# Float32 queries, keys and output projection, weight splits moved into the patch stage, and value products one group later in a vision tower with a mixture-of-experts layer

## The chip, the cores and the metric

The kernel runs on one core of one Trainium2 chip. The metric is the device time of one execution, in microseconds (us). The engines are TensorE (PE, with its weight loads as PEld), VectorE (DVE), ScalarE (ACT), GpSimd (POOL) and SyncE (SP, which here only issues transfers). Each runs its own instruction list in order and waits on semaphores where a line says so.

## The reference, cut to what matters

```python
patches = patchify(images, 16)                     # 32 images, 36 tokens each: 1152 tokens of 768
h = patches @ W_proj.T + b_proj + pos_emb          # 256 features
n = layernorm(h)
q, k, v = heads(n @ Wq.T) * d**-0.5, heads(n @ Wk.T), heads(n @ Wv.T)      # 16 heads of 16
s = q @ k.T                                        # inside each image
attn = where(causal, 1 + s + 0.5 * s * s, 0)
o = (attn @ v) / (sum(attn) + 1e-6)
h = h + merge(o) @ Wo.T
x = layernorm(h)
scores = softmax(x @ gate_w.T); top 2 of 8 experts # weights comb
h = h + sum_e comb_e * (silu(x @ w1[e]) * (x @ w3[e])) @ w2[e] + shared_ffn(x)
```

The products that feed the top-2 choice need nearly float32 precision. The kernel gets it in two ways: a float32 matmul, or three float16 matmuls of operands that are split into a high and a low half (hi·hi, hi·lo, lo·hi).

## The kernel before, in words

**Patch stage.** The 1152 tokens are 9 tiles T of 128. For each tile TensorE makes six float32 matmuls (`mm`, L917), VectorE adds them to position plus bias (`patch_res`, L577) and makes the layer norm: statistics (L581, L585), ScalarE's square root (L411), a reciprocal (L589) and the normalised tile `xh1` (`ln_apply`, L593). TensorE turns it (`xt`, L926), ScalarE writes its high half (`x_hi`, L406) and VectorE its low half (`x_lo`, L598). GpSimd adds the bias to three tiles of positions at a time (L358), after `bias_in` and `pos_in`, which come through ScalarE's transfer queue behind the patch weights (L393 to L397). The nine patch tiles come through SyncE's queue (L271), and behind them the first three pieces of expert weights. The attention weights are split during tiles 4 to 7 (`w_hi` L402, `w_lo` L572).

**Expert splits.** Each of the eight experts has six pieces of weights (704 or 768 columns; I call them chunks). A chunk lands in one of three stage buffers (SyncE, L219), ScalarE writes its high half (`expert_hi`, L232), VectorE its low half (`expert_lo`, L236). The load of chunk n waits until chunk n-3 has been split. Experts 0 to 5 (36 chunks) are split around the attention.

**Attention.** The 32 images go in 11 groups g of three (108 tokens). For one group, in order of dependence: `project` on TensorE makes queries and keys (24 float16 matmuls into bank 0) and values (6 into bank 1, L905 to L907); ScalarE evicts queries twice (even and odd heads) and keys (`qk_hi`, L433 to L435), and the values (`v_ev`, L426); VectorE writes the low halves (`qk_lo`, L624); TensorE makes the scores (L966), ScalarE squares them in four parts (`squares`, L442), VectorE masks them in four parts (`masked`, L637); TensorE multiplies by the values (`values`, L982); ScalarE copies the result out (`o_evict`, L454); TensorE turns it by query (`by_query`, L991); VectorE divides by the row sums (`o_norm`: L643, L645, L647); TensorE turns it back (`turn_o`, L997); ScalarE and VectorE write its two halves (`oT_hi` L448, `oT_lo` L630). `attend(g)` on each engine is one step of the written order: TensorE does scores(g), by_query(g-1), project(g+1), values(g), turn_o(g-1).

**Behind it.** Nine tiles of output projection (`oproj`, three float16 passes), second layer norm, turning and gate logits; then routing, the shared feed-forward, GpSimd's scatter of the tokens (L377) and 25 blocks of expert work.

## Time and profile before

| | us |
|---|---|
| median of 3 runs | 388.79 |
| lowest, highest | 384.36, 389.58 |
| the profiled execution | 385.3 |
| its span, first to last instruction | 383.6 |

| engine | busy us | share of the span |
|---|---|---|
| PE | 313.9 | 82% |
| DVE | 220.0 | 57% |
| ACT | 161.5 | 42% |
| POOL | 77.9 | 20% |

The mean granted clock of TensorE over the span is 0.914. The page's chain of waits gives PE 51%, DVE 19%, DMA 11%, POOL 5% of the span. A busy share is an average over stages with different limits, so the rows below are cut by stage: patches to about 46 us, attention to 131.5, output projection and gate to 154.4, routing and shared feed-forward to about 208, expert blocks to the end.

### The profile page before, as it was taken

The numbers are of one execution on the slowest core, as the hardware profiler recorded it, in microseconds if no ns is written. First come the engines' busy times: TensorE is split into PE (matmuls) and PEld (weight loads), VectorE is DVE, ScalarE is ACT, GpSimd is POOL, SyncE is SP. The second block draws the span as 40 slices with busy tenths as digits, with TensorE's granted clock in tenths as the row PEclk, the third lists the DMA queues.
The fourth block names the chain that finished last, engine by engine and source line by source line (L and its number), as shares of the span: only waits on it lengthen the run. The fifth ranks groups of instructions, "written<-read, shape, count | busy, mean of one in ns | idle before, by whom it ended". The sixth has DMA issues, their size and how long they took to land.

```text
span 383.6 us, 8358 instructions
## 1 busy us (share of the span) xinstructions
PE 313.9 (82%) x2716; PEld 236.1 (62%) x2717; DVE 220.0 (57%) x538; ACT 161.5 (42%) x383; POOL 77.9 (20%) x129
## 2 busy tenths in 40 slices
PE   4399677687676676897837999999999999999982
PEld 3278466576555466574523677777777777777751
DVE  0257768999999598896721444444344444444440
ACT  0113378978989354454411333323232332323220
POOL 5500010100110000057700112213131221313131
PEclk9879868998999786899866999999999999999997
DMA  7940046766665220338950122322313232221212
GB/s 255 393 163 2 1 158 211 227 218 202 188 223 159 73 82 3 113 110 254 292 91 28 29 41 41 41 41 30 52 27 43 39 41 41 37 45 27 29 14 27
DMA packets 27762, 39.24 MB, mean 102 GB/s; under 512 B 5984, under 2 KB 20192, under 8 KB 27616
## 3 DMA queue, kind: packets, MB, share of 16 engines
q1 hardware_dynamic: 19696, 25.42, 22.7%
q0 software_dynamic: 5456, 9.25, 11.8%
q10 hardware_dynamic: 2592, 4.33, 3.1%
q8 instruction: 11, 0.18, 0.2%
q14 instruction: 7, 0.06, 0.1%
HBM read 28.57 MB, written 10.42 MB: 102 GB/s over the span
## 4 chain that ended last, share of the span: by engine, by line
PE 51%; DVE 19%; DMA 11%; POOL 5%; issue 5%; ACT 4%; SPq 1%; ACTq 1%; POOLq 0%; DVEq 0%
PE bank L905 14%; PE bank L907 13%; PE bank L906 13%; DMA stage<-in_L_ffn_w 5%; PE bank L1133 5%; POOL slots_x L377 5%; DVE experts L236 3%; DMA hres<-in_pos 3%; PE bank L917 2%; DVE experts L637 2%; DVE stats L581 2%; PE bank L1098 1%; DVE experts L624 1%; DVE hres L577 1%; DMA slots_x<-xh,slot 1%
## 5 line engine op out<-in xcount | busy, mean ns | idle before, releaser
L905 PE MATMUL bank<-experts,fw 128*128 x350 | 104.8, 299 | 3.7 <-DVE fw L873 1.9
L906 PE MATMUL bank<-experts,fw 128*128 x350 | 104.4, 298 | 0.0
L907 PE MATMUL bank<-experts,fw 128*128 x350 | 104.3, 298 | 0.0
L387 POOL DMA_INDIRECT out<-fw,meta x25 | 38.8, 1553 | 149.1 <-DVE fw L864 149.1
L856 DVE SCALAR_TENSOR_TENSOR fw<-bank,fw 128x352 f32<-128x352 f32 x50 | 26.2, 524 | 51.9 <-ACT fw L550 51.9
L550 ACT ACTIVATE fw<-bank 128x352 f32<-128x352 f32 x50 | 23.1, 463 | 62.1 <-PE bank L907 62.1
L905 PEld LDWEIGHTS bank<-experts,fw 128*128 128x128 f16 x350 | 34.4, 98 | 20.7 <-issue 10.0
L907 PEld LDWEIGHTS bank<-experts,fw 128*128 128x128 f16 x350 | 34.4, 98 | 12.5
L906 PEld LDWEIGHTS bank<-experts,fw 128*128 128x128 f16 x350 | 34.4, 98 | 11.3
L555 ACT ACTIVATE fw<-bank 128x512 f16<-128x512 f32 x25 | 14.9, 597 | 57.8 <-PE bank L1133 57.8
L917 PE MATMUL bank<-experts 128*128 128x256 f32 x108 | 29.0, 427 | 5.2 <-DMA experts<-in_w_proj 5.2
L377 POOL DMA_INDIRECT slots_x<-xh,slot x18 | 20.0, 1109 | 59.8 <-DVE slot L787 54.7
L236 DVE SCALAR_TENSOR_TENSOR experts<-stage,experts 128x704 f16<-128x704 f32 (+3 forms) x32 | 28.6, 900 | 5.2 <-ACT experts L232 5.2
L232 ACT ACTIVATE experts<-stage 128x704 f16<-128x704 f32 (+3 forms) x32 | 26.0, 815 | 8.0 <-DMA stage<-in_L_ffn_w 7.9
L869 DVE SCALAR_TENSOR_TENSOR fw<-bank,fw 128x512 f16<-128x512 f32 x25 | 17.3, 691 | 20.4 <-ACT fw L555 20.4
L864 DVE TENSOR_SCALAR fw<-bank,wts 128x256 f32<-128x256 f32 x25 | 12.1, 483 | 28.2 <-PE bank L907 25.6
L917 PEld LDWEIGHTS bank<-experts 128*128 128x128 f32 x108 | 22.8, 219 | 8.7 <-issue 4.8
L442 ACT ACTIVATE experts<-bank,one 108x432 f32<-108x432 f32 x44 | 23.8, 638 | 1.6 <-PE bank L966 1.6
L637 DVE SCALAR_TENSOR_TENSOR experts<-experts,amask 108x432 f32<-108x432 f32 x44 | 23.7, 599 | 1.1 <-ACT experts L442 1.1
L369 POOL DMA_DIRECT2D slots_x<-xh x9 | 6.9, 771 | 83.7 <-PE bank L966 83.7
L1133 PE MATMUL bank<-ident,fw 128*128 128x128 f32 x150 | 21.9, 282 | 0.9 <-DVE fw L856 0.9
L577 DVE SCALAR_TENSOR_TENSOR hres<-bank,hres 128x256 f32<-128x256 f32 x18 | 7.4, 412 | 20.5 <-POOL hres L358 15.3
(179 smaller groups left out, 586.4 us busy)
## 6 DMA issues: line engine op xcount, KB each, us to landing
stage<-in_L_ffn_w SPq DMA_DIRECT2D x24, 352.0 KB, 3.7
experts<-in_patches SPq DMA_DIRECT2D x9, 384.0 KB, 10.4
fw<-slots_x SPq DMA_DIRECT2D x25, 128.0 KB, 2.1
slots_x<-xh POOLq DMA_DIRECT2D x8, 397.5 KB, 4.8
stage<-in_L_ffn_w SPq DMA_DIRECT2D x8, 384.0 KB, 3.7
xh<-in_L_ffn_w SPq DMA_DIRECT2D x6, 352.0 KB, 3.6
xh<-in_L_ffn_w SPq DMA_DIRECT2D x6, 256.0 KB, 2.8
hres<-in_pos ACTq DMA_DIRECT2D x3, 384.0 KB, 11.5
```

The lines of the kernel that those rows point to most:

```text
L232: nc.scalar.activation(dst, staged(c, late)[:, 0:size], ACT.Copy, scale=WS).then_inc(s("w_hi"), 1)
L236: nc.vector.scalar_tensor_tensor(dst, staged(c, late)[:, 0:size], WS, hi, ALU.mult, ALU.subtract).then_inc(s("w_lo"), 1)
L377: pool.indirect_dma_start(slots_x, bass.IndirectOffsetOnAxis(slot[:, k, T:T + 1], 0), xh2[:, T, :], None).then_inc(s("scat"), 16)
L387: pool.indirect_dma_start(acc, bass.IndirectOffsetOnAxis(meta[:, b, E:E + 1].bitcast(I32), 0), ysb[:, b % 2, :], None, compute_op=ALU.add) ...
L442: nc.scalar.activation(probs[0:GT, a, 4 * r:4 * r + 4, :], bank[2 + r][0:GT, 0:4 * GT].rearrange("p (h q) -> p h q", h=4), ACT.Square, bia ...
L637: v.scalar_tensor_tensor(pr, pr, 1.0, amask[0:GT, :].unsqueeze(1).to_broadcast([GT, 4, GT]), ALU.add, ALU.mult).then_inc(s("a_rdy"), 1)
L856: ins = v.scalar_tensor_tensor(hid[:, i * HALF:(i + 1) * HALF], bank[2 * i + 1][:, 0:HALF], 1 / (XS * WS), gate[:, i * HALF:(i + 1) * HALF ...
L905: t.matmul(psum, stat(0), lo, start=first, stop=False)
L906: t.matmul(psum, stat(0), hi, start=False, stop=False)
L907: return t.matmul(psum, stat(1), hi, start=False, stop=last)
L917: ins = t.matmul(bank[4 + T % 2][:, 0:D], px[:, T, k * P:(k + 1) * P], wproj_in[:, k * D:(k + 1) * D], start=k == 0, stop=k == PDC - 1)
L1133: ins = t.transpose(bank[4 + k // 4][0:m, (k % 4) * P:(k % 4 + 1) * P], hid[:, k * P:k * P + m], ident[:, :])
```

## The change

The transfers of the positions move from ScalarE's queue into SyncE's, behind patch tiles 1, 4 and 7. `xh1` and the bias move to another buffer. Chunks 0 to 5 are split during tiles 3 to 8, chunks 6 to 8 just ahead of the first group, and the other 27 inside the groups in the numbers of `IN_GROUP`; none is left for behind the attention. Queries and keys are written once, in float32, and the scores are 8 float32 matmuls in place of 24 float16 ones. The output projection is one float32 pass over a float32 `oT`. VectorE evicts the values. `values(g-1)` stands in TensorE's step of group g, behind `turn_o(g-2)` and ahead of `project(g+1)`. The term 1e-6 comes from an extra row of ones and of 2e-6, so the addition L643 goes. The loops over groups on ScalarE and VectorE are unrolled.

```diff
+EARLY = [(e, c) for e in range(6) for c in range(6)]
+BEFORE = 9
+IN_GROUP = (3, 2, 3, 2, 3, 2, 3, 2, 3, 2, 2)
...
                 sp.dma_start(px[:, T, :], x[T]).then_inc(s(f"px_in{T}"), 16)
+                if T % 3 == 1:
+                    i = T // 3
+                    sp.dma_start(hres[:, 3 * i:3 * i + 3, :], pos_rows[:, 3 * i:3 * i + 3, :]).then_inc(s(f"pos_in{i}"), 16)
...
+            pool.wait_ge(s("pb_add"), 3)
+            nc.gpsimd.memset(probs[96:P, :, :, :], 1.0).then_inc(s("probs_z"), 1)
...
# ScalarE, patch loop
-                if 4 <= T < 8:
-                    w_hi(T - 4)
+                if 3 <= T < 6:
+                    w_hi(T - 3)
                 if T + 1 < TILES:
                     std_dev(T + 1, "")
+                if 3 <= T < TILES:
+                    expert_hi(act, *EARLY[T - 3])
...
# ScalarE, one group
+            def attend(g, chunks):
+                squares(g, g % 2)
+                if g >= 1:
+                    o_evict(g - 1)
+                if g < GROUPS - 1:
+                    qk_ev(g + 1, (g + 1) % 2)
+                for e, c in chunks:
                     expert_hi(act, e, c)
...
# VectorE, patch loop
+                if 3 <= T < 6:
+                    w_lo(T - 3)
+                if T >= 3:
+                    expert_lo(dve, *EARLY[T - 3])
...
# VectorE, one group
+            def attend(g, chunks):
+                if g >= 2:
+                    oT_ev(g - 2, GT)
+                masked(g, g % 2)
+                for e, c in chunks:
                     expert_lo(dve, e, c)
+                if g < GROUPS - 1:
+                    v_ev(g + 1, (g + 1) % 2)
+                if g >= 1:
+                    o_norm(g - 1, (g - 1) % 2)
...
# TensorE
+                for c in range(DC):
+                    for r in range(4):
+                        rows = slice(32 * r, 32 * r + 32)
+
+                        ins = t.matmul(bank[2 + r][0:GT, 2 * c * GT:2 * (c + 1) * GT], qk[rows, a, 4 + c, :],
+                                       qk[rows, a, c:c + 3:2, :], start=True, stop=True)
...
                 scores(g, a)
+                if start >= 2:
+                    turn_o(g - 2, a)
                 if start >= 1:
-                    by_query(g - 1, start >= 2)
+                    values(g - 1, 1 - a)
                 if start < GROUPS - 1:
                     project(g + 1, 1 - a)
-                values(g, a)
                 if start >= 1:
-                    turn_o(g - 1, 1 - a)
+                    by_query(g - 1)
...
                 for k in range(DC):
-                    ins = passes(bank[OP[T % 4]][:, 0:D], lambda h: oT[:, h, k, tokens(T)],
-                                 wT[:, 0, 3, k * D:(k + 1) * D], wT[:, 1, 3, k * D:(k + 1) * D], k == 0, k == DC - 1)
+                    ins = t.matmul(bank[OP[T % 4]][:, 0:D], oT[:, k, tokens(T)], w_in[:, 3, k * D:(k + 1) * D],
+                                   start=k == 0, stop=k == DC - 1)
```

The order of instructions at three places. VectorE in the patch loop, tile 4 before (L572 is `w_lo`, then the next tile's residual and statistics):

```order
L589 RECIPROCAL rstd<-std 128x1 [waits sd]
L593 TENSOR_SCALAR experts<-hres,mv,rstd 128x256 [waits rs]
L598 SCALAR_TENSOR_TENSOR xa<-bank,xa 128x2x128 [waits x_hi]
L572 SCALAR_TENSOR_TENSOR fw<-experts,fw 128x512 [waits fw_hi]
L577 SCALAR_TENSOR_TENSOR hres<-bank,hres 128x256 [waits h_mm]
L581 BN_STATS stats<-hres 128x6 [waits h_res]
L585 BN_AGGR mv<-stats 128x2 [waits st]
```

and the same loop in the changed kernel (L556 is `w_lo`, L237 `expert_lo`):

```order
L561 SCALAR_TENSOR_TENSOR hres<-bank,hres 128x256 [waits h_mm]
L565 BN_STATS stats<-hres 128x6 [waits h_res]
L569 BN_AGGR mv<-stats 128x2 [waits st]
L556 SCALAR_TENSOR_TENSOR fw<-experts,fw 128x512 [waits fw_hi]
L237 SCALAR_TENSOR_TENSOR experts<-stage,experts 128x704 [waits w_hi]
L573 RECIPROCAL rstd<-std 128x1 [waits sd]
L577 TENSOR_SCALAR ob<-hres,mv,rstd 128x256 [waits rs]
L582 SCALAR_TENSOR_TENSOR xa<-bank,xa 128x2x128 [waits x_hi]
```

The split of a chunk now stands between the statistics of the next tile and its reciprocal. ScalarE's list has the square root of that tile ahead of the chunk's high half. Next, VectorE in group 2, before:

```order
L630 SCALAR_TENSOR_TENSOR ob<-bank,ob 128x2x108 [waits oT_hi]
L637 SCALAR_TENSOR_TENSOR experts<-experts,amask 108x432 [waits sq] x4
L643 TENSOR_SCALAR zz<-bank 108x16 [waits o_turn]
L645 RECIPROCAL rz<-zz 108x16 [waits o_z]
L647 TENSOR_TENSOR experts<-bank,rz 108x256 [waits o_r]
L236 SCALAR_TENSOR_TENSOR experts<-stage,experts 128x768 [waits w_hi]
L624 SCALAR_TENSOR_TENSOR experts<-bank,even,experts 128x216 [waits qk_hi]
```

and in the changed kernel (L614 is `oT_ev`, L620 `masked`, L609 `v_ev`, L626 and L628 `o_norm`):

```order
L614 COPY ob<-bank 128x2x108 [waits oT_mm]
L620 SCALAR_TENSOR_TENSOR experts<-experts,amask 108x432 [waits sq] x4
L237 SCALAR_TENSOR_TENSOR experts<-xh,experts 128x704 [waits w_hi]
L237 SCALAR_TENSOR_TENSOR experts<-stage,experts 128x704 [waits w_hi]
L237 SCALAR_TENSOR_TENSOR experts<-stage,experts 128x768 [waits w_hi]
L609 TENSOR_SCALAR experts<-bank 108x16x16 [waits o_mm,v_mm]
L626 RECIPROCAL rz<-bank 108x16 [waits o_turn]
L628 TENSOR_TENSOR experts<-bank,rz 108x256 [waits o_r]
```

The division has moved from right behind the masks to the end of the group, behind all its splits. TensorE in the changed kernel, group 2 (L936 scores, L966 `turn_o`, L951 `values`, L878 the first matmul of `project`, L960 `by_query`):

```order
L936 MATMUL bank<-experts 108x216 [waits sq,qk_ev]
L936 MATMUL bank<-experts 108x216 x7
L966 MATMUL bank<-ident,experts 128x108 [waits o_n]
L966 MATMUL bank<-ident,experts 128x108
L951 MATMUL bank<-experts 32x108 [waits a_rdy,v_ev,o_raw]
L951 MATMUL bank<-experts 32x108 x15
L878 MATMUL bank<-xa,fw 128x108
...
L960 MATMUL bank<-ident,experts 108x128 [waits oT_s,o_raw]
L960 MATMUL bank<-ident,experts 108x128 x3
```

`turn_o`, which waits for the division (`o_n`), used to be the last item of a step; it now stands ahead of the values and the next projection.

## Rows read from the trace of the kernel before

**Rows 1.** Busy time by stage: length, PE, PEld, DVE, ACT, POOL, granted clock, DMA

```profile
52.50:131.50 79.00, 55.67 (x966) 46.14 (x960) 71.23 (x149) 65.63 (x138) 7.47 (x10) 0.91 0.62 192
```

**Rows 2.** Chain that ended last, front: start us, us, what

```profile
3.08 10.23 DMA hres<-in_pos
...
15.29 0.44 DVE hres L577
...
18.30 1.71 DVE experts L593
```

**Rows 3.** Line L395, the transfer of the bias, issued at 2.24 us

```profile
DMA to landing us min/median/max: 9.1/9.1/9.1
```

**Rows 4.** Timeline of POOL (start us, us, engine line op): a memset

```profile
19.09 0.76 POOL L360 MEMSET xh<- 128x795 f32 x1
```

**Rows 5.** Timeline of the patch stage, VectorE and ScalarE, one tile

```profile
37.42 0.18 DVE L585 BATCH_NORM_AGGREGATE mv<-stats 128x2 f32<-128x6 f32 x1
...
37.84 0.36 ACT L406 ACTIVATE xa<-bank 128x256 f16<-128x256 f32 x1
37.96 0.16 DVE L589 RECIPROCAL rstd<-std 128x1 f32<-128x1 f32 x1 [0.36 <-ACT std L411]
...
38.82 0.68 DVE L572 SCALAR_TENSOR_TENSOR fw<-experts,fw 128x512 f16<-128x512 f32 x1
...
39.42 0.42 DVE L577 SCALAR_TENSOR_TENSOR hres<-bank,hres 128x256 f32<-128x256 f32 x1
...
40.34 0.18 DVE L585 BATCH_NORM_AGGREGATE mv<-stats 128x2 f32<-128x6 f32 x1
```

**Rows 6.** Timeline of VectorE, attention: two low halves in a row

```profile
94.77 0.89 DVE L236 SCALAR_TENSOR_TENSOR experts<-xh,experts 128x704 f32 x1
95.58 0.88 DVE L236 SCALAR_TENSOR_TENSOR experts<-stage,experts 128x704 f32 x1
```

**Rows 7.** Chain that ended last: the load released by the second of them

```profile
97.42 4.01 DMA stage<-in_L_ffn_w
```

**Rows 8.** Timelines of DVE, PE and ACT, one group of the attention

```profile
82.34 2.15 DVE L637 SCALAR_TENSOR_TENSOR experts<-experts,amask 108x432 f32<-108x432 f32 x4
83.03 0.21 PE L905 MATMUL bank<-xa,fw 128*128 x1
84.37 0.44 ACT L433 ACTIVATE experts<-bank,even 128x216 f16<-128x216 f32 x1
84.62 0.25 DVE L645 RECIPROCAL rz<-zz 108x16 f32<-108x16 f32 x1
84.91 0.42 DVE L647 TENSOR_TENSOR experts<-bank,rz 108x256 f32<-108x256 f32 x1
84.92 0.97 PE L982 MATMUL bank<-experts 108*32 108x108 f32 x32
85.26 0.39 ACT L426 ACTIVATE experts<-bank 108x256 f32<-108x256 f32 x1
85.82 0.40 PE L997 MATMUL bank<-ident,experts 108*128 108x108 f32 x2
87.24 1.00 PE L966 MATMUL bank<-experts 32*108 32x216 f16 x24 [1.01 <-DVE experts L624]
```

**Rows 9.** Timeline of PE, first output projections, two tiles

```profile
131.53 0.40 PE L905 MATMUL bank<-fw,ob 128*128 128x256 f16 x1 [0.72 <-DVE ob L630]
...
132.78 0.42 PE L905 MATMUL bank<-fw,ob 128*128 128x256 f16 x1
```

**Rows 10.** Busy time of a stretch at the lower clock, columns as rows 1

```profile
75.18:78.60 3.42, 3.42 (x31) 3.36 (x32) 3.35 (x8) 2.04 (x5) 0.00 (x0) 0.50 0.82 303
```

**Rows 11.** Timelines of PE and ACT: projection and values at the lower clock

```profile
75.89 0.30 PE L905 MATMUL bank<-xa,fw 128*128 x1
...
78.29 0.44 ACT L433 ACTIVATE experts<-bank,even 128x216 f16<-128x216 f32 x1 [1.38 <-PE bank L907]
...
124.93 2.00 PE L982 MATMUL bank<-experts 108*32 108x108 f32 x32
```

More of the change, by code:

```diff
@@ L450, in o_evict @@
             def o_evict(g):
                 act.wait_ge(s("o_mm"), g + 1)
[L452 removed]
+                if g:
                     act.wait_ge(s("o_turn"), g)
                 nc.scalar.copy(oraw, bank[6][:, 0:4 * GT].rearrange("p (i q) -> p i q", i=4)).then_inc(s("o_raw"), 1)
[L456 to L471 removed]
@@ L485, in _ @@
+            qk_ev(0, 0)
+            x_hi(TILES - 1)
+            for e, c in EARLY[6:BEFORE]:
+                expert_hi(act, e, c)
+            act.wait_ge(s("probs_z"), 1)
+            n = BEFORE
+            for g in range(GROUPS):
+                attend(g, EARLY[n:n + IN_GROUP[g]])
+                n += IN_GROUP[g]
+            assert n == len(EARLY)
             o_evict(GROUPS - 1)
-            oT_hi(GROUPS - 2, GT)
-            oT_hi(GROUPS - 1, TOK - GT * (GROUPS - 1))
-            for c in range(4, 6):
-                expert_hi(act, 5, c)
@@ L956, in scores @@
             def scores(g, a):
-                pe.wait_ge(s("qk_lo"), g + 1)
-                for pair in ((0, 1), (2, 3)):
-                    for c in range(DC):
-                        for key, query in ((0, 1), (0, 0), (1, 0)):
-                            for r in pair:
-                                rows = slice(32 * r, 32 * r + 32)
-                                ins = t.matmul(bank[2 + r][0:GT, 2 * c * GT:2 * (c + 1) * GT],
-                                               qk[rows, a, key, 4 + c, :], qk[rows, a, query, c:c + 3:2, :],
-                                               start=(key, query) == (0, 1), stop=key == 1)
-                                if c == DC - 1 and key == 1:
-                                    ins.then_inc(s("s_mm"), 1)
+                pe.wait_ge(s("qk_ev"), g + 1)
+                if not (isinstance(g, int) and g == 0):
+                    pe.wait_ge(s("sq"), 4 * g)
+                for c in range(DC):
[3 more added lines that the diff above has]
+                                       qk[rows, a, c:c + 3:2, :], start=True, stop=True)
+                        if c == DC - 1:
+                            ins.then_inc(s("s_mm"), 1)
             def values(g, a):
@@ L1019, in _ @@
             attend(10, 0)
-            by_query(GROUPS - 1, True)
+            turn_o(GROUPS - 2, 1)
+            values(GROUPS - 1, 0)
+            by_query(GROUPS - 1)
             turn_o(GROUPS - 1, 0)
-            pe.wait_ge(s("oT_lo"), GROUPS)
+            pe.wait_ge(s("oT_s"), GROUPS)
+            pe.wait_ge(s("gate_in"), 16)
             def oproj(T):
```

172 lines of the change are left out of this document (56 added, 116 removed).

## The prediction

> **What bounds the kernel now.** I read the busy time by stage first. In the 79.0 us of the attention (first squaring to first output projection) VectorE is busy 71.2, ScalarE 65.6, TensorE 55.7, at a mean granted clock of 0.91 [rows 1]: a group takes 7.2 us and VectorE is nearly the limit. The chain of waits shows the front: the positions land at 13.3 us, and VectorE starts at 15.29 behind GpSimd's bias addition [rows 2]. Then I took link durations from the timelines. Every stage after the attention follows from its end in order, so I carry a shift there through to the end unchanged. The profiled execution took 385.3; the median of the runs is 388.79, 0.9% more. The sum is made against 385.3.
>
> **Front.** The positions leave ScalarE's queue, but the bias addition also waits for the bias, which stays behind the patch weights: issued at 2.24, landing 9.1 later, 11.3 [rows 3]. So VectorE starts at 11.3 + 2.0 = 13.3 in place of 15.3, a gain of 2.0 (bounds: 0 if the bias is late, 4 if it lands two earlier). Further, one normalisation took 1.71 us [rows 2] while GpSimd worked, about 1.3 of it waiting; on the new times tile 0 misses that, and TensorE idles less before tile 2. I count 3.7 us of lead at the statistics of tile 4.
>
> **Splits in the patch stage.** Now a tile takes 40.34 - 37.42 = 2.92 [rows 5]. ScalarE is free 0.42 after the statistics start, the high half takes 0.80, so the low half starts at 1.25; its pitch is 0.81 [rows 6]. The rest of the tile is 2.92 less 0.54 (statistics to reciprocal) less 0.60 (`w_lo`) [rows 5] = 1.78. New period 1.25 + 0.80 + 1.78 = 3.83, for four tiles: 4 x 0.91 = +3.6. The lead is gone: the statistics of tile 8 come at the same time as before. Its normalisation comes 1.4 later, but `project(0)` no longer waits for tile 8.
>
> **Before the first group.** A stage buffer is filled again about 5.0 us after its low half: 95.58 + 0.88 = 96.46 to 97.42 + 4.01 = 101.43 [rows 6, 7]. Chunk 5 is split by 47.0, so chunk 8 lands at 52.0, its high half ends at 52.8 and the first squaring follows, against 52.5 before: +0.2, though six more chunks are done.
>
> GpSimd gets a new memset of 3456 columns; at 795 columns in 0.76 us [rows 4] that is 3.3 us, at about 18.6 to 21.9, where the normalisation of tile 1 falls. The 1.71 us row [rows 2] shows that a normalisation can be held by GpSimd. I take +0.5 (0 to 2). The Trainium skill, SBUF — State Buffer, "Who interferes with whom", says that GpSimd and a VectorE operation in a two-port mode exclude each other for a whole instruction. By it the normalisation would wait for the entire memset and the sum would be about 1 us higher; the long row agrees.
>
> **The groups: a new loop.** VectorE sheds the low halves of queries, keys and output and half a chunk per group and gains v_ev: masks 2.15, chunks 2.05, v_ev 0.34, division 0.71, copy 0.3, so 5.5 busy. But the new order closes a loop of one group. The division o_norm(g-1) is the last item of VectorE's group; turn_o(g-1) waits for it, and values(g) and project(g+2) stand behind it on TensorE; the eviction of those queries stands on ScalarE ahead of the group's high halves; the low halves wait for these; v_ev and o_norm(g) stand behind them. Links, at full clock [rows 8]:
> - turn_o 0.25; values 85.82 - 84.92 = 0.90; projection to eviction 84.37 - 83.03 = 1.34: 2.5
> - eviction of queries and keys 85.26 - 84.37 = 0.89; first high half 0.84 with its signal: 4.2
> - low halves at 0.82: 2.46 for three, 1.64 for two; v_ev 0.34; division 85.33 - 84.62 = 0.71
>
> That is 7.8 us with three chunks and 7.0 with two, 7.4 on average, with 2.5 chunks; the old groups took 7.2 with three. The masks (2.15 [rows 8]) end 3.0 us into the loop, 1.2 before the first high half, so they are hidden, and stage buffers refilled in 5.0 us come 1 us in time. Eight turns: 4 x 7.8 + 4 x 7.0 = 59.2.
>
> Ahead of them, groups 0 and 1 are slowed by refills (chunk 11 lands 5.0 us after the low half of chunk 8, which ends at 53.7): from the first squaring to o_norm(0) 14.0. Behind them: 0.95 until the last masks, 2.15 masks, two splits 1.7, division 0.7, turn 0.25, values 0.95, copy and turn by query 1.3, division and turn 1.1, last copy 0.3: 9.4. Sum 82.6 against 79.0: **+3.6**.
>
> **The clock.** In each turn TensorE now works about 4.5 us in one piece, then waits 2.9 for the division; before, it waited about 1 (1.01 in the last of [rows 8]). At the lower level (0.50) [rows 10] the piece costs more: the projection 78.29 - 75.89 = 2.40 against 1.34, values 2.00 against 0.97 [rows 8, 11], with the turn 2.3 per turn of the loop, now on the path. Bounds: 0 (never) and 8 x 2.3 = 18. Between them I take five of eight turns with half of it each, **+6**, because such stretches follow idle pieces and these are twice as long; +1 more in the tail.
>
> **Scores.** 8 float32 matmuls of 216 columns, two passes each: 16 passes of 0.18 us are 2.9 in sequence. The 24 old ones are 2.2 in sequence and took 1.00 [rows 8], so row groups overlap; with four at once I take 0.9. They run while VectorE splits, at no cost. With the gate clock they matter (rival C).
>
 The first result comes 0.4 later; four tiles stand ahead of the first turned tile, so it is late by 1.8, of which I take 0.9 as VectorE's stall; VectorE loses two chunks whose place a wait for ScalarE partly fills, -0.7. Sum +0.6. The link over ScalarE that goes is already out of the tail. Unrolled lists and the extra 0.5 us issues on SyncE cost nothing: both queues run far ahead.
>
> **Sum.** 0.2 + 0.5 + 3.6 + 7 + 0.6 = +11.9: 385.3 + 11.9 = 397. The median stood higher than the profiled run, so I give **398**.
>
> **Rivals.**
> - **A, the clock stays up** (27%). The loop is 7.4 and nothing else: 385.3 + 4.9 = 390, no change. For it: 0.91 in the stage now [rows 1], with waits already. Against: waits of 2.9.
> - **B, not slower but faster: VectorE's busy time sets the groups** (10%). If the loop does not close as I read it, groups run at 5.5: 11 x 5.5 + 7 for the tail = 67.5 against 79: 385.3 - 11.5 + 1.3 = 375. It decides at a period below 6.0, where the sum falls under -2%. Against it stand the order rows; for it, that VectorE's work per group really falls from near 7 to 5.5.
> - **C, the scores do not overlap** (8%): 2.9 us in place of 0.9, TensorE waits only 0.9 per turn and the clock stays up. The loop does not lengthen at the upper level: 390 as in A. The Trainium skill, TensorE: Matmul & The Clock Gate, "Part 3: Packing small matmuls", says that four row groups run at once, 3.07 times as fast; by it C falls away. That float32 does so no row here shows.
> - **D, the lower level in every turn** (9%): 385.3 + 4.9 + 18 = 408.
> - **E, the front lands early** (8%): bias and positions at 9 us and no memset stall, with the clock as in A: 390 - 3 = 387.
> - The forecast, 392 to 403, has the remaining 38%.
>
> **Numbers.** A measurement here can tell about 2% (7.7 us) from no change, so slower begins at 393 on the profiled scale. Slower: nine tenths of the forecast and D, 0.43. Same: the rest of the forecast, A, C and most of E, 0.46. Faster: B and a little of E, 0.11. The likeliest single case is still the forecast. The range leaves out B and most of D: 385 to 407.
>
> **What would show it.** The same statistics row of tile 8 near 43 us, and tiles 3.8 apart; first squaring near 53; divisions 7.8 and 7.0 us apart (more with the lower clock), TensorE's turn right behind each, VectorE idle 1 to 2 us between the last mask and the first low half; granted clock near 0.75 in the groups; first output projection at 135 to 143. I am wrong if divisions are under 6.5 apart, if ScalarE's high halves run ahead of the evictions, or if VectorE has no idle before the splits.

## The result, and the profile after

The changed kernel takes 398.88 us (median of four runs, 396.04 to 400.42), the kernel before 386.84 in the same set of runs (384.36 to 389.58): the ratio is 1.030, 95% interval 1.020 to 1.041. It is slower by about 12 us; the lower end of the interval stands just at 2%. The profiled execution took 400.42, the longest of its four, with a span of 398.7; the span before is 383.6, so +15.1 in the two traces, more than in the medians. The steps below are measured in the two traces and so add up to 15.1.

Busy time by stage of the changed kernel: length, then PE, PEld, DVE, ACT, POOL, granted clock, DMA share, GB/s. The stages are first squaring to first division, eight turns of the group loop (from the end of one division to the end of the ninth), and from there to the first output projection.

```profile
51.72:65.37 13.65, 8.11 (x104) 6.16 (x103) 10.88 (x18) 12.12 (x25) 1.56 (x2) 0.86 0.72 202
65.37:134.09 68.72, 47.81 (x672) 40.17 (x672) 44.16 (x85) 42.63 (x85) 4.92 (x7) 0.83 0.48 145
134.09:146.10 12.01, 7.29 (x79) 4.84 (x79) 6.25 (x14) 2.91 (x5) 0.00 (x0) 0.50 0.36 109
```

The attention (first squaring to first output projection) was 79.0 us at a clock of 0.91 with VectorE busy 71.2 [rows 1]. It is now 13.65 + 68.72 + 12.01 = 94.4, and VectorE is busy only 61.3 of it. The work was taken off VectorE as planned, and the stage became 15.4 us longer: no engine bounds it any more. The first squaring itself comes at 51.72 in place of 52.54 (-0.8), and from the first output projection to the gate's first reduction it takes 169.48 - 146.10 = 23.4 in place of 22.8 (+0.5). Behind that the two traces run equally long (229.2 each). 15.4 - 0.8 + 0.5 is the whole difference. Two of these parts vary from trace to trace where the code is the same: in the changed kernel and the five variants below that do not touch the patch stage, the first squaring comes between 51.37 and 52.53, and the stretch behind the gate, which no variant changes, takes 227.0 to 230.7. So the -0.8 is hardly more than this spread; the 15.4 is far above it.

The waits of TensorE and VectorE over the whole span say who waits: the engine and line that wait, for what, us in total, times, longest.

```profile
PE bank L966 <- DVE experts L628: 26.5, 11, 3.3
...
DVE experts L237 <- ACT experts L233: 34.2, 25, 3.0
DVE ob L614 <- PE bank L966: 6.3, 11, 0.7
```

L966 is turn_o, L628 the division of o_norm, L237 a low half, L233 a high half, L614 the copy of the turned output. TensorE waits 26.5 us for the division, eleven times; VectorE waits 34.2 for high halves (part of it in later stages) and 6.3 for the turn. In the eight turns alone it is 21.6 for TensorE, and for VectorE 20.1 and 4.2. They wait for each other in a ring, and one turn of it, at the upper clock, can be followed row by row (timelines of VectorE, TensorE and ScalarE, in order of time; a row with x2 or more stands for that many instructions):

```profile
100.38 0.42 DVE L628 TENSOR_TENSOR experts<-bank,rz 108x256 f32<-108x256 f32 x1
100.86 0.41 PE L966 MATMUL bank<-ident,experts 108*128 108x108 f32 x2 [2.41 <-DVE experts L628]
101.20 0.97 PE L951 MATMUL bank<-experts 109*32 109x108 f32 x32
...
101.61 2.15 DVE L620 SCALAR_TENSOR_TENSOR experts<-experts,amask 108x432 f32<-108x432 f32 x4
...
103.45 0.44 ACT L435 ACTIVATE experts<-bank,even 128x216 f32<-128x216 f32 x1 [0.69 <-PE bank L880]
...
104.35 1.48 ACT L233 ACTIVATE experts<-stage 128x704 f16<-128x704 f32 x2
104.60 1.00 PE L936 MATMUL bank<-experts 32*108 32x216 f32 x16
105.18 1.69 DVE L237 SCALAR_TENSOR_TENSOR experts<-stage,experts 128x704 f16<-128x704 f32 x2 [1.42 <-ACT experts L233]
...
106.79 0.89 DVE L237 SCALAR_TENSOR_TENSOR experts<-xh,experts 128x704 f16<-128x704 f32 x1
107.59 0.42 DVE L609 TENSOR_SCALAR experts<-bank 108x256 f32<-108x256 f32 x1
...
108.21 0.42 DVE L628 TENSOR_TENSOR experts<-bank,rz 108x256 f32<-108x256 f32 x1
108.69 0.41 PE L966 MATMUL bank<-ident,experts 108*128 108x108 f32 x2 [3.09 <-DVE experts L628]
```

From the division's end at 100.80, each link up to the start of the next: turn, values and projection, until the first eviction at 103.45 (+2.65); evictions, until the first high half at 104.35 (+0.90); that one, until the first low half at 105.18 (+0.83); three low halves, until the value eviction at 107.59 (+2.41); value eviction, reciprocal and division, until the division's end at 108.63 (+1.04). That is 7.83 us. The masks (2.15, from 101.61) are long done when the first low half may start, and VectorE shows the hole of 1.42 ahead of it. The 16 score records of 1.00 us stand beside the low halves and ahead of TensorE's wait of 3.09.

### The profile page after: what moved, and what is told of

It reads as the page before. It is cut to its first block, busy times and chain, and to the rows that moved or that the text cites. A ratio compares the mean times of both kernels' runs of the same rounds, so it can differ in the third digit from the quotient of the medians.

```text
span 398.7 us, 7936 instructions
## 1 busy us (share of the span) xinstructions
PE 325.4 (82%) x2610; PEld 243.7 (61%) x2611; DVE 211.9 (53%) x504; ACT 155.9 (39%) x360; POOL 81.8 (21%) x133
## 4 chain that ended last, share of the span: by engine, by line
PE 58%; DVE 16%; ACT 8%; DMA 7%; POOL 5%; issue 4%; POOLq 0%; ACTq 0%; SPq 0%; DVEq 0%
PE bank L878 15%; PE bank L880 14%; PE bank L879 13%; DVE experts L237 6%; PE bank L1110 5%; POOL slots_x L385 5%; PE bank L951 3%; ACT experts L233 3%; DMA ob<-in_L_tok_b_proj 2%; PE bank L890 2%; DMA stage<-in_L_ffn_w 2%; PE bank L1007 2%; PE bank L1075 1%; PE bank L966 1%; DVE experts L628 1%
## 5 line engine op out<-in xcount | busy, mean ns | idle before, releaser
L878 PE MATMUL bank<-experts,fw 128*128 x350 | 104.5, 299 | 3.6 <-DVE fw L846 1.9
L395 POOL DMA_INDIRECT out<-fw,meta x25 | 38.8, 1553 | 147.4 <-DVE fw L837 143.7
L829 DVE SCALAR_TENSOR_TENSOR fw<-bank,fw 128x352 f32<-128x352 f32 x50 | 26.2, 525 | 51.5 <-ACT fw L534 51.5
L878 PEld LDWEIGHTS bank<-experts,fw 128*128 128x128 f16 x350 | 34.4, 98 | 20.7 <-issue 10.1
L237 DVE SCALAR_TENSOR_TENSOR experts<-stage,experts 128x704 f16<-128x704 f32 (+1 forms) x32 | 28.5, 904 | 18.1 <-ACT experts L233 18.1
L890 PEld LDWEIGHTS bank<-experts 128*128 128x128 f32 x108 | 22.8, 219 | 9.0 <-issue 5.0
L233 ACT ACTIVATE experts<-stage 128x704 f16<-128x704 f32 (+1 forms) x32 | 25.2, 806 | 6.1 <-DMA stage<-in_L_ffn_w 6.1
L837 DVE TENSOR_SCALAR fw<-bank,wts 128x256 f32<-128x256 f32 x25 | 12.1, 484 | 28.2 <-PE bank L880 25.6
L966 PE MATMUL bank<-ident,experts 108*128 108x108 f32 x22 | 5.3, 331 | 26.5 <-DVE experts L628 26.5
L620 DVE SCALAR_TENSOR_TENSOR experts<-experts,amask 108x432 f32<-108x432 f32 x44 | 23.7, 601 | 0.0
```

Of the source, the lines that this page charges most:

```text
L233: nc.scalar.activation(dst, staged(c, late)[:, 0:size], ACT.Copy, scale=WS).then_inc(s("w_hi"), 1)
L237: nc.vector.scalar_tensor_tensor(dst, staged(c, late)[:, 0:size], WS, hi, ALU.mult, ALU.subtract).then_inc(s("w_lo"), 1)
L395: pool.indirect_dma_start(acc, bass.IndirectOffsetOnAxis(meta[:, b, E:E + 1].bitcast(I32), 0), ysb[:, b % 2, :], None, compute_op=ALU.add) ...
L620: v.scalar_tensor_tensor(pr, pr, 1.0, amask[0:GT, :].unsqueeze(1).to_broadcast([GT, 4, GT]), ALU.add, ALU.mult).then_inc(s("a_rdy"), 1)
L829: ins = v.scalar_tensor_tensor(hid[:, i * HALF:(i + 1) * HALF], bank[2 * i + 1][:, 0:HALF], 1 / (XS * WS), gate[:, i * HALF:(i + 1) * HALF ...
L878: t.matmul(psum, stat(0), lo, start=first, stop=False)
```

## The experiments

**The theory.** The changed kernel is slow because of one ring per group: the division is the last item of VectorE's group, and the turn, the values and the next projection stand behind it on TensorE; the eviction of these queries, the high halves, the low halves and the next division follow. At the upper clock a turn of the ring is 7.8 us with three chunks and 7.0 with two; on top of it, TensorE idles so long in each that it often works at the lower clock. The front's gain and the splits of the patch stage nearly cancel. **The rivals**: the float32 products cost the time; the early splits cost it; refilled stage buffers set the groups; the lower clock comes from elsewhere. Ratios are to the kernel before in the same set of runs, whose median was 386.0, 385.1 and 383.9 us in the three further sets. The kernel before differs by up to 3 us from set to set, so a difference in us to the changed kernel, whose runs are in the first set (386.84), is given twice where it matters: between the medians, and by the ratios (the difference of two ratios times 385).

### The ring opened at the division

```
                 masked(g, g % 2)
+                if g >= 1:
+                    o_norm(g - 1, (g - 1) % 2)
                 for e, c in chunks:
                     expert_lo(dve, e, c)
                 if g < GROUPS - 1:
                     v_ev(g + 1, (g + 1) % 2)
-                if g >= 1:
-                    o_norm(g - 1, (g - 1) % 2)
```

> The changed kernel with one edit on VectorE: the division o_norm(g-1) stands right behind the masks of group g, ahead of the low halves and the value eviction. Theory (the loop of one group, closed by the division standing last): the turn no longer waits for the low halves, so TensorE goes on right behind the masks, the divisions come 5.5 to 6.5 us apart (VectorE's own work 5.5) in place of the 8.6 of the changed kernel (68.7 us in eight turns), TensorE's idle ahead of the turn falls from 26.5 us under 8, and the time falls by 15 to 25 us, to 375 to 385. Rival 1 (the float32 products are the cost, not the order): the groups stay near 8.6 apart and the time within 3 us of the changed kernel. Rival 2 (refilled stage buffers set the groups): periods near 8, the idle moves from VectorE's wait for evictions to ScalarE's wait for chunks, gain under 5 us.

Measured: 374.77 us, 24.1 below the changed kernel (22 by the ratios), ratio 0.973 (0.966 to 0.980): this one move makes the change faster than the kernel before. Busy time of the eight turns and of the stretch behind them, same columns as above:

```profile
62.13:110.98 48.85, 41.15 (x680) 31.07 (x672) 43.50 (x86) 42.13 (x85) 5.68 (x8) 0.97 0.70 211
110.98:121.78 10.80, 6.09 (x78) 3.91 (x78) 7.95 (x16) 5.08 (x9) 0.00 (x0) 0.66 0.44 131
```

Eight turns take 48.85 in place of 68.72, 6.1 us each, with the same VectorE work (43.50 against 44.16) and a clock of 0.97. TensorE's wait for the division over the whole span is

```profile
PE bank L966 <- DVE experts L628: 1.9, 2, 1.1
```

in place of 26.5. The float32 products and the early splits are all still there, so neither of them is what makes the changed kernel slow. In the group around 86 us the same links are now unlinked (timelines of VectorE, TensorE and ScalarE):

```profile
86.66 0.42 DVE L628 TENSOR_TENSOR experts<-bank,rz 108x256 f32<-108x256 f32 x1
87.04 0.96 DVE L237 SCALAR_TENSOR_TENSOR experts<-stage,experts 128x768 f16<-128x768 f32 x1
87.34 0.41 PE L966 MATMUL bank<-ident,experts 108*128 108x108 f32 x2
88.10 0.84 ACT L233 ACTIVATE experts<-xh 128x768 f16<-128x768 f32 x1 [1.09 <-DMA xh<-in_L_ffn_w]
```

The low half starts right behind the division (87.04, as the division's row ends) instead of ahead of it, and the turn runs beside it. The last row shows what is late next: ScalarE waits 1.09 for a refilled stage buffer. So the refill rival is real, and not the first limit: in these eight turns ScalarE waits 5.9 us for refills and VectorE 4.7 for high halves, with VectorE itself busy 43.50 of 48.85.

### The ring opened at the projection

```
                 scores(g, a)
-                if start >= 2:
-                    turn_o(g - 2, a)
                 if start >= 1:
                     values(g - 1, 1 - a)
                 if start < GROUPS - 1:
                     project(g + 1, 1 - a)
+                if start >= 2:
+                    turn_o(g - 2, a)
```

(and the copy of the turned output behind the masks on VectorE)

> The changed kernel with the same loop opened at another link: on TensorE turn_o(g-2) stands behind values(g-1) and project(g+1), and its copy on VectorE stands behind the masks; the division stays last. Theory: what cost the time is that the projection stood behind the turn, so here the projection runs as soon as the masks of the group before are done, the high halves are ready when VectorE has done the masks, and the gain is 12 to 22 us, near that of the division moved forward. If the gain needs the division early (for example because the low halves are late by refills), this one gains under 5 us. Rival (float32 products): no change.

Measured: 379.55 us, 19.3 below the changed kernel (17 by the ratios), ratio 0.987 (0.979 to 0.994). The eight turns take 48.52 (from 65.36 to 113.88, 6.1 each) at a clock of 0.96, though the division is still the last item on VectorE. Cutting the ring at another link gives the same period; it was the ring, not the place of the division as such. The rest (4.8 above the kernel with the division moved) lies in the traces outside these turns: its first division ends 3.2 later (65.36 against 62.13), from first output projection to gate it takes 23.8 in place of 22.7, and the stretch behind the gate, where the code is the same, is 1.5 longer.

### The idle filled

```
                 scores(g, a)
+                if start >= 1:
+                    for _ in range(16):
+                        t.matmul(bank[0][:, 0:D], wT[:, 0, 0, 0:P], wT[:, 0, 1, 0:D], start=True, stop=True)
                 if start >= 2:
                     turn_o(g - 2, a)
```

> The changed kernel with 16 float16 matmuls of 256 columns added per group behind the scores, into a bank that nobody reads then (their results are used by nothing), where TensorE otherwise waits for the division: 16 x 0.107 = 1.7 us at the upper clock, 3.4 at the lower. Theory: the loop stays (7.8 and 7.0 us), and the lower clock is a cost of its own, caused by TensorE's idle in each group. If the added work keeps the clock up, the granted clock of the eight turns rises from 0.83 to over 0.95, the turns come 7.0 to 7.8 apart (59 to 61 us in place of 68.7) and the time falls by 7 to 10 us, to 389 to 393, though work was added. If the lower clock comes from elsewhere, the clock stays near 0.83 and the time is the same or up to 8 us longer, since where the clock is low the added 3.4 us outlast the wait of 2.9.

Measured: 389.78 us, 9.1 below the changed kernel (7.6 by the ratios) though 128 matmuls were added in the eight turns, ratio 1.010 (1.004 to 1.017). The turns and what lies behind them:

```profile
66.36:126.27 59.91, 51.96 (x800) 41.85 (x800) 44.16 (x85) 42.47 (x85) 4.92 (x7) 1.00 0.54 168
126.27:137.46 11.19, 5.91 (x78) 3.90 (x78) 6.15 (x13) 2.55 (x5) 0.00 (x0) 0.72 0.38 112
```

The clock is 1.00 throughout, and the divisions are 7.88, 7.14, 7.82, 7.20, 7.82, 7.09, 7.94 and 7.02 apart: the ring at the upper clock, alone. In the changed kernel they are 9.46, 8.17, 9.24, 8.56, 7.83, 7.89, 9.52 and 8.05 apart: seven of the eight turns pay for the lower clock, 0.8 to 1.6 each and 8.8 together. The lower of the two levels (0.50, 1.2 GHz) no longer occurs there. Since only TensorE's idle was changed, the lower clock in the groups comes from that idle. TensorE still waits for the division, 11.4 us in eleven waits. The ring and the clock are two separate costs: 60 of the 68.7 us are the ring, 8.8 the clock.

### The suspected float32 scores, twice

```
                         ins = t.matmul(bank[2 + r][0:GT, 2 * c * GT:2 * (c + 1) * GT], qk[rows, a, 4 + c, :],
                                        qk[rows, a, c:c + 3:2, :], start=True, stop=True)
+                        ins = t.matmul(bank[2 + r][0:GT, 2 * c * GT:2 * (c + 1) * GT], qk[rows, a, 4 + c, :],
+                                       qk[rows, a, c:c + 3:2, :], start=True, stop=True)
```

> The changed kernel with each of the eight float32 score matmuls issued twice (16 records of 1.00 us in all become 32, near 2.0 us at the upper clock). Theory: TensorE waits 1.4 to 3.3 us for the division right behind the scores, so the added 1.0 us per group is hidden; it also shortens the idle, so the lower clock comes less often: time from 2 us above to 5 us below the changed kernel (394 to 401). Rival (the float32 scores are on the path that makes the changed kernel slow): 8 to 11 us more, 407 to 410.

Measured: 392.96 us, 5.9 below the changed kernel, 1 us better than the theory's best, ratio 1.024 (1.018 to 1.030). By the ratios it is only 2.4 below, and the two intervals overlap, so the times alone do not show that it is faster; they do show that it is not 8 to 11 us slower, as it would be if the scores were on the path. The trace shows the rest. The eight turns take 61.46 at a clock of 0.94 (from 65.65 to 127.11), the wait for the division is down from 26.5 to

```profile
PE bank L968 <- DVE experts L628: 19.1, 11, 2.7
```

(L968 is turn_o there). The divisions are 7.88, 7.14, 8.61, 7.20, 7.82, 7.08, 8.71 and 7.02 apart: six of the eight are those of the filled kernel to 0.01, and only two still pay for the lower clock, 0.8 each. The added microsecond lies in TensorE's wait and shortens the idle that costs the clock. The float32 scores are not on the path.

### The float32 output projection, twice

```
-                for k in range(DC):
+                for k in (0, 1, 0, 1):
                     ins = t.matmul(bank[OP[T % 4]][:, 0:D], oT[:, k, tokens(T)], w_in[:, 3, k * D:(k + 1) * D],
```

> The changed kernel with the float32 matmuls of every output projection issued twice (each tile 1.03 us more at the upper clock, 2.1 at the lower). Theory: only the four tiles that stand ahead of the first turned tile are partly seen: 4 x 1.03 to 4 x 1.5 us more ahead of it, of which VectorE shows half to all as idle; later tiles (1.03 in a period of about 2.1) fit beside VectorE's work: 2 to 6 us above the changed kernel, 401 to 405. Rival (the float32 projection is on the path in each tile): 9 x 1.03 or more, over 408. Rival (not on the path at all): within 1 us.

Measured: 401.99 us, 3.1 above the changed kernel (5.7 by the ratios), ratio 1.045 (1.038 to 1.051). From first output projection to gate its trace takes 173.22 - 145.40 = 27.8 in place of 23.4. VectorE's first residual additions (L561, timeline of VectorE in this kernel) wait for it:

```profile
149.31 0.42 DVE L561 SCALAR_TENSOR_TENSOR hres<-bank,hres 128x256 f32<-128x256 f32 x1 [3.97 <-PE bank L1007]
151.65 0.42 DVE L561 SCALAR_TENSOR_TENSOR hres<-bank,hres 128x256 f32<-128x256 f32 x1 [0.71 <-PE bank L1007]
```

In the changed kernel the first of them starts 2.21 behind the first matmul (148.31 against 146.10); here it is 3.91, and the second waits too. Nine tiles of double work would be over 9 us, so the later ones are hidden. The projection's cost is real but confined to the tiles at the front, as the small +0.5 of the change itself says.

### The front alone

The kernel before, with only the position transfers moved to SyncE's queue:

```
                 sp.dma_start(px[:, T, :], x[T]).then_inc(s(f"px_in{T}"), 16)
+                if T % 3 == 1:
+                    i = T // 3
+                    sp.dma_start(hres[:, 3 * i:3 * i + 3, :], pos_rows[:, 3 * i:3 * i + 3, :]).then_inc(...)
...
-            for i in range(3):
-                act.dma_start(hres[:, 3 * i:3 * i + 3, :], pos_rows[:, 3 * i:3 * i + 3, :]).then_inc(...)
```

> The kernel before with one edit: the position transfers are issued from SyncE's queue between the tiles, as in the change; the bias stays where it was and nothing is split earlier. Theory: VectorE starts 1.6 to 2 us earlier (13.3 to 13.7 in place of 15.29), this lead is carried through the patch stage, and the time is 1.5 to 4 us below that of the kernel before, 381.5 to 384 on its profiled run of 385.3. Rival (the patch stage is bound by refills or by the weights of the attention, not by its start): the first squaring stays at 52.5 and the time within 1 us.

Measured: 381.67 us (ten runs), ratio 0.991 (0.986 to 0.997), 3.4 us by the ratio. VectorE starts at 13.59 in place of 15.29 and the first squaring comes at 49.06 in place of 52.54, 3.5 earlier. The lead is 3.2 at the statistics of tile 4 (28.36 against 31.58), and without the early splits it lasts to the first squaring and shows in the time.

### The early splits taken back, with the ring closed and open

`BEFORE = 2`, `IN_GROUP = (4, 3, 3, 3, 3, 3, 3, 3, 3, 3, 3)`, and the two calls of the patch loop (`expert_hi`, `expert_lo`) removed; the second kernel has the division behind the masks as well.

> The changed kernel with the six splits of the patch stage taken back, and one of the three ahead of the groups (two splits ahead of the groups, then 4 and ten times 3 in the groups, as in the kernel before, but for the last two, which also stand in groups). Theory: the patch tiles come 2.9 apart again (3.5 us back), the first squaring is 5 to 6 us earlier, every turn of the loop has three low halves (7.8 at the upper clock, 4 x 0.8 = 3.2 more), and two chunks more in the first two groups and one in the last cost 2.5: the sum is within 3 us of the changed kernel, 396 to 402. Rival (the nine early splits are what makes the changed kernel slow): 5 us or more faster than the changed kernel. Rival (they are what saves it): 5 us or more slower.

> The same as the one with the splits taken back, and the division right behind the masks. Theory: the loop is open, VectorE's own work (5.9 with three chunks) and the refills set the groups at 6.3 to 6.8, so it gains 15 to 20 us on the one with the splits taken back alone, 378 to 383; against the division moved in the changed kernel (374.8) the splits' place costs 2 to 7, since now every chunk in a group is on the path while VectorE is nearly full. Rival (the splits' place is neutral here too): 373 to 377.

Measured, ring closed: 401.6 us, ratio 1.047 (1.036 to 1.058), beside the changed kernel's 1.030 (1.020 to 1.041): 2.7 us slower by the medians and 6.4 by the ratios, with intervals that just overlap, so the times do not settle between no change and the rival that the early splits save 5 us. The first squaring comes at 44.40, 7.3 earlier, and the gate's first reduction at 169.43, where it was 169.48: in the traces every microsecond of it is given back, 4.9 of them in the eight turns:

```profile
60.95:134.61 73.66, 50.06 (x672) 41.82 (x672) 47.54 (x89) 45.33 (x88) 4.92 (x7) 0.79 0.49 155
```

Measured, ring open: 379.55 us, ratio 0.987 (0.977 to 0.997), 22 us below the one with the ring closed. Against the division moved in the changed kernel (0.973, 0.966 to 0.980) the early splits are worth 4.8 us, though the two intervals just overlap. With the ring open VectorE is nearly the limit (47.09 busy of the 52.14 of the eight turns, against 43.50 of 48.85), so a split done ahead of the groups is a split less on it.

The last of these also bounds what was not isolated, since no run takes the float32 products or the later values back by themselves. It has the front, the float32 products and the values one group later, but neither early splits nor the ring; the front alone gave 0.991 (0.986 to 0.997). The two intervals overlap: what float32 and the later values bring together, once the ring is open, is within what these runs can tell from nothing.

### The patch stage

The expert's high half ahead of the next tile's root on ScalarE:

```
-                if T + 1 < TILES:
-                    std_dev(T + 1, "")
                 if 3 <= T < TILES:
                     expert_hi(act, *EARLY[T - 3])
+                if T + 1 < TILES:
+                    std_dev(T + 1, "")
```

> The changed kernel with one edit on ScalarE in the patch stage: the high half of an expert chunk stands ahead of the square root of the next tile, not behind it. Theory (the patch tile's chain statistics, root, high half, low half, next statistics sets 3.80 us per tile): the high half now runs while VectorE normalises, so the tiles 4 to 8 come 2.9 to 3.4 us apart, the statistics of tile 8 at 41.2 to 42.5 in place of 43.87; part of it is lost again, since the refilled stage buffers come no earlier: first squaring at 49.5 to 51.5 in place of 51.7, time 0 to 3 us under the changed kernel. Rival (the tile is set by VectorE's own work): periods stay at 3.8.

Measured: 396.18 us, 2.7 below the changed kernel by the medians; the ratio, 1.031 (1.021 to 1.041), is that of the changed kernel in its own set, so this is not told from no change by the times. The trace is plain: tiles 3.24 to 3.36 apart in place of 3.80, statistics of tile 8 at 41.54 in place of 43.87 (timeline of VectorE, the low half with no wait ahead of it):

```profile
41.54 0.18 DVE L569 BATCH_NORM_AGGREGATE mv<-stats 128x2 f32<-128x6 f32 x1
41.64 0.93 DVE L237 SCALAR_TENSOR_TENSOR experts<-stage,experts 128x768 f16<-128x768 f32 x1
42.48 0.16 DVE L573 RECIPROCAL rstd<-std 128x1 f32<-128x1 f32 x1
```

The first squaring comes at 48.28, earlier than I had expected (49.5 to 51.5), so refills took nothing back there.

### GpSimd kept busy

```
+            for i in range(6):
                 nc.gpsimd.memset(probs[96:P, :, :, :], 1.0).then_inc(s("probs_z"), 1)
-            pool.wait_ge(s("probs_z"), 1)
+                pool.wait_ge(s("probs_z"), i + 1)
```

(and ScalarE, ahead of its first group, waits for the sixth)

> The changed kernel with GpSimd's memset of 3456 columns done six times in a row (3.0 us each, from 20.3 to about 38.4). Theory: VectorE's normalisations (tensor_scalar, float32 from SBUF to SBUF, 0.41 us alone) wait for the end of the memset that runs, up to 3.0 us each, while the scalar_tensor_tensor rows (residual 0.42, low halves 0.66 and 0.89) keep their durations: four to six tiles of the patch stage are longer by 1 to 3 us, the statistics of tile 8 come 5 to 12 us later than 43.87, the time is 5 to 12 us longer. Rival (the rows of 1.72 and 0.70 us had another cause): all normalisations but one stay at 0.41 and the time is that of the changed kernel.

Measured: 400.94 us (two runs), 2.1 above the changed kernel, ratio 1.044 (1.033 to 1.054), 5.2 above by the ratios. The instructions, timelines of VectorE and GpSimd:

```profile
24.20 2.27 DVE L578 TENSOR_SCALAR ob<-hres,mv,rstd 128x256 f32<-128x256 f32 x1
...
28.36 1.17 DVE L578 TENSOR_SCALAR ob<-hres,mv,rstd 128x256 f32<-128x256 f32 x1
...
31.00 0.66 DVE L557 SCALAR_TENSOR_TENSOR fw<-experts,fw 128x512 f16<-128x512 f32 x1
32.12 0.89 DVE L237 SCALAR_TENSOR_TENSOR experts<-stage,experts 128x704 f16<-128x704 f32 x1 [0.47 <-ACT experts L233]
33.12 2.51 DVE L578 TENSOR_SCALAR ob<-hres,mv,rstd 128x256 f32<-128x256 f32 x1
...
20.28 18.27 POOL L367 MEMSET experts<- 32x3456 f32 x6
```

Six memsets of 3.045 end at 23.3, 26.4, 29.4, 32.5, 35.5 and 38.6. Three normalisations are held by them, as shown: they end at 26.47, 29.53 and 35.63, each 0.1 behind the end of a memset, wherever they began, in place of 0.41 after their start. The split rows (0.66, 0.89), which also read SBUF, are not touched. The Trainium skill, SBUF — State Buffer, "Who interferes with whom", says that a tensor_scalar can enter a two-port mode that waits for GpSimd's whole instruction, while an operation with two SBUF inputs is held only by GpSimd work that reads SBUF; both rows agree with it.

Whether the time missed the theory stays open: 5 to 12 us were expected, and 2.1 (medians), 2.9 (spans of the two traces) or 5.2 (ratios) came. In the traces the first squaring is 5.4 later, as expected (57.15 against 51.72), but the eight turns take 66.64 in place of 68.72 and the stretch behind them 11.20 in place of 12.01, at clocks of 0.85 and 0.69 in place of 0.83 and 0.50. So behind a shift ahead of the attention other turns fell at the lower clock, and in this trace that gave back 2.9; one trace of each does not show that it always would.

### The best of them together

The division behind the masks, the high half ahead of the root, and the bias transfer first in ScalarE's queue.

> The changed kernel with three edits: the division right behind the masks, the high halves of the patch stage ahead of the root, and the bias transfer first in ScalarE's queue. Theory: the division's gain (374.8 in the run before this) stays, and the front gives 1 to 4 us more: 371 to 374 us. If the refilled buffers set the start of the groups, the front gives nothing and the time is 374 to 376.

Measured: 370.73 us, ratio 0.966 (0.956 to 0.976), faster than both kernels and 28 us below the changed one (25 by the ratios). Its interval overlaps that of the division moved alone (0.966 to 0.980), so what the other two edits add is seen in the trace only. The first squaring comes at 47.89, the eight turns take 48.32. The bias brought nothing: VectorE starts at 14.13 instead of 13.65 and now waits for TensorE's first patch matmuls, whose weights come behind the bias, so the gain of the front is the high half's.

## Why the prediction was right, and where it was not

The forecast was 398 us, slower, by the ring and the clock. The result is 398.9. The mechanism was right; that the number came within 1 us is luck, since the sum came out by errors of both signs, and in the traces it was short: +11.9 forecast, +15.1 measured. The range, 385 to 407, was wide enough to hold three of the rivals as well. Two of the signs named in advance missed: the first output projection came at 146.10, not at 135 to 143, and the granted clock in the groups was 0.83, not 0.75.

**Front.** VectorE started at 13.65 (13.3 forecast), behind the bias as foreseen. The lead at the statistics of tile 4 is 31.58 - 28.68 = 2.9, not 3.7: the term for the held normalisation was too large. In the changed kernel two were held, for 1.3 and 0.3 us, by other neighbours (timelines of VectorE and GpSimd):

```profile
18.64 1.72 DVE L577 TENSOR_SCALAR ob<-hres,mv,rstd 128x256 f32<-128x256 f32 x1
...
21.88 0.42 DVE L561 SCALAR_TENSOR_TENSOR hres<-bank,hres 128x256 f32<-128x256 f32 x1 [1.19 <-PE bank L890]
...
23.55 0.70 DVE L577 TENSOR_SCALAR ob<-hres,mv,rstd 128x256 f32<-128x256 f32 x1
...
18.41 1.80 POOL L363 TENSOR_TENSOR hres<-hres,ob 128x768 f32<-128x768 f32 x1 [2.11 <-DMA hres<-in_pos]
20.27 3.01 POOL L366 MEMSET experts<- 32x3456 f32 x1
23.34 0.76 POOL L368 MEMSET xh<- 128x795 f32 x1
```

Tile 1 was held by a bias addition (18.41 to 20.21) and tile 2 by the small memset (23.34 to 24.10), not by the new memset (3.01, I had 3.3), which fell on no normalisation at all. And the long hold cost nothing: VectorE then waited 1.19 more for the patch matmuls of tile 2, on which TensorE was busy without a gap from 17.5 to 22.0, at a granted clock of 0.62. The charge of +0.5 for the memset was wrong, and the part of the lead that I had booked for the held row did not come.

**Patch stage.** The tiles came 3.80 apart (3.83 forecast), four times (timeline of VectorE, first and last of the five statistics):

```profile
28.68 0.18 DVE L569 BATCH_NORM_AGGREGATE mv<-stats 128x2 f32<-128x6 f32 x1
...
43.87 0.18 DVE L569 BATCH_NORM_AGGREGATE mv<-stats 128x2 f32<-128x6 f32 x1
```

Tile 8 is at 43.87 (before, two tiles of 2.92 behind 37.42 [rows 5], 43.26), so the lead is gone, as I said. The chain that I gave for it was tested by moving the high half: the tiles are 3.24 to 3.36 apart.

**First squaring.** 51.72; I had 52.8 and 0.5 for the memset. The larger part of this miss is the refill of chunk 8: its high half starts at 51.02, where I had it landing at 52.0. Chunk 5 was split by 47.83 and not by 47.0, so this refill took 3.2 us in place of my 5.0. Part may be spread, since the same code gives 51.37 to 52.53.

**The ring.** This was the main step, and it held: 7.83 against my 7.8, with the links 2.65, 0.90 + 0.83 and 2.41 + 1.04 where I had 2.5, 1.7 and 3.5, and with the clock held up 59.91 for eight turns against 59.2. The masks are hidden, the refills come in time, the turn starts 0.06 behind the division.

**The clock: the term with the largest error.** I took "five of eight turns with half of it each, +6". Seven of eight turns paid, 1.26 on average, 8.8 in all. The price per turn was about right (1.15 forecast); how often it is paid was not. In the tail I gave +1 on 9.4; the tail took 12.01, at 0.50 from beginning to end, +2.6. With the clock up in its first part (the kernel with the idle filled) it takes 11.19, 5.31 of it up to the division of the last group, for which I had 5.5; so the first part's working was right. Behind it the last values, turns and copies cost 5.88 (5.88 or 5.89 in ten of these kernels alike), where I had 3.9. At the lower clock values take 1.68 in place of 0.97, the turn by query 1.10 in place of 0.60, and each of two turns of the output 0.62 in place of 0.41, 1.6 together, and I had added them all at the upper:

```profile
140.82 1.68 PE L951 MATMUL bank<-experts 109*32 109x108 f32 x32
142.59 0.52 ACT L453 COPY experts<-bank 128x432 f32<-128x432 f32 x1 [4.13 <-PE bank L951]
143.17 1.10 PE L960 MATMUL bank<-ident,experts 128*108 128x128 f32 x4 [0.66 <-ACT experts L453]
```

(timelines of the changed kernel, the last group). So in the attention +10.6 was forecast and +15.4 came: 2.8 more clock in the turns, 1.6 more in the tail, 0.7 more of the ring itself, 0.35 less ahead of it. The first squaring's error of 1.5 on the other side made up for a third of it. The rest of the agreement in the medians is the 1 us that I had put on top of the sum, and a profiled run that was the longest of four.

**Scores and output projection.** 16 records in 1.00 us (0.9 forecast), so float32 row groups do overlap, which closes rival C; the Trainium skill, TensorE: Matmul & The Clock Gate, "Part 3: Packing small matmuls", has four row groups at once, and the row agrees. The projection cost +0.5 (0.6 forecast).

**The rivals.** A (the clock stays up, 390) is what the kernel with the idle filled shows: 389.8. B (375, VectorE's busy time sets the groups) is what the change gives without the ring: 374.8 with the division moved. Both agree better than their terms do. For A the attention was to be 3.6 longer than before, and in the filled kernel it is 6.2 longer (137.46 - 52.24 = 85.2 against 79.0). For B the groups were to be 5.5 apart; they are 6.1, with waits for refills, and 2.2 of the 12.1 us by which that trace is shorter than the kernel before lie behind the gate, where nothing was changed. Whether the ring closes, which decides between B and the others, was read from the order of the instructions. What decides between A and the forecast, how often the lower clock comes, was a value taken between two bounds. D (every turn at the lower clock) was nearer than I gave it: seven of eight, but at about half of its price each (1.26 against 2.3). E did not come: bias and positions were not early, and sending the bias first does not help.

## What to carry to other kernels

When work is moved off the busiest engine, follow one item of each loop from engine to engine through the new order: if a program's last item is what the next engine's first item waits for, the period is the sum of the links, and no engine's busy time bounds it any more. An item that another engine waits for goes ahead of the ones that nobody waits for; here that is one move of two lines, worth 22 to 24 us. Price the clock apart from the period: here TensorE waited up to 3.3 us in periods of 7 to 8, and the lower clock was paid in seven of eight turns and in the whole tail, where I had counted five. And take doubling the suspected work as a test: if the kernel does not become longer by what was added, that work was most likely not on the path; the trace has to confirm it, since added work can also raise the clock, as here.

## What the runs showed of the hardware

- TensorE's idle in a loop has a price beyond itself: 16 otherwise useless float16 matmuls per group raised the granted clock in the groups from 0.83 to 1.00 and took 9.1 us off (7.6 by the ratios), and with doubled float32 scores the clock there was 0.94 and the eight turns 61.46 us in place of 68.72.
- A float32 tensor_scalar from SBUF to SBUF (0.41 us) waits for the instruction that GpSimd is in, up to 2.1 us here, while a scalar_tensor_tensor of two SBUF operands keeps its 0.66 and 0.89 beside a memset. A memset of 32 partitions x 3456 columns takes 3.01.
- Eight float32 matmuls of 216 columns on four row groups (16 records) take 1.00 us together at the upper clock.
